# Gated cross-attention with routed experts: record scatters spread over four steps, a later routing wait on GpSimd, and the length mask as one TensorE product

**Profile.** How to read it: one execution, slowest core, us unless ns; L and a number is a source line. 1 busy time by engine, 2 the same in 40 slices (tenths; PEclk the granted TensorE clock), 3 DMA queues, 4 the chain that set the end, 5 groups by cost and what they waited for, 6 DMA issues and landing times.

```text
span 1021.0 us, 28199 instructions
## 1 busy us (share of the span) xinstructions
PE 929.7 (91%) x8690; PEld 694.3 (68%) x8691; DVE 698.6 (68%) x1796; ACT 550.4 (54%) x1575; POOL 629.5 (62%) x665
## 2 busy tenths in 40 slices
PE   6899999999999999999999998189999999999993
PEld 6678877777777777777777776146666666666662
DVE  6669899999999999999999978323333333333331
ACT  3567766666666766766766665034343343434331
POOL 2757667867777776776776774435545555555552
PEclk9899999999999999999999999589999999999997
DMA  6212231321221221321221221013333333333432
GB/s 220 60 34 67 68 79 32 77 69 30 77 68 31 80 65 33 84 58 36 81 58 48 58 59 39 26 34 62 56 51 57 57 58 55 56 58 52 62 53 26
DMA packets 94484, 60.58 MB, mean 59 GB/s; under 512 B 54699, under 2 KB 87171, under 8 KB 94435
## 3 DMA queue, kind: packets, MB, share of 16 engines
q1 hardware_dynamic: 78754, 41.25, 14.9%
q0 software_dynamic: 15680, 18.69, 11.4%
HBM read 36.57 MB, written 18.29 MB: 54 GB/s over the span
## 4 chain that ended last, share of the span: by engine, by line
DMA 28%; PE 24%; issue 17%; DVE 16%; ACT 9%; POOL 3%; SPq 1%; DVEq 1%; ACTq 1%; POOLq 0%
DMA out_dram<-o,pair 26%; PE bank L369 5%; PE bank L371 5%; PE bank L370 5%; ACT e L617 3%; PE bank L423 3%; DVE qp L809 3%; DVE nmx L757 2%; ACT oTh L624 2%; DVE vl L842 2%; PE bank L562 1%; PE bank L413 1%; PE bank L445 1%; PE bank L464 1%; POOL pair_list L1098 1%
## 5 line engine op out<-in xcount | busy, mean ns | idle before, releaser
L617 ACT ACTIVATE e<-bank,nmx 128x77 f32<-128x77 f32 x512 | 124.1, 329 | 145.4 <-DVE nmx L757 145.3
L1111 POOL DMA_INDIRECT out_dram<-o,pair x71 | 112.1, 1579 | 140.0 <-ACT o L708 87.2
L922 DVE TENSOR_TENSOR xTl<-bank,xTh 128x256 bf16<-128x256 f32 x71 | 30.2, 425 | 218.4 <-ACT xTh L692 218.4
L1061 POOL TENSOR_TENSOR qt<-qs,cst 128x256 f32<-128x256 f32 x128 | 97.1, 778 | 56.7 <-DVE tok L915 30.9
L692 ACT ACTIVATE xTh<-bank 128x256 f16<-128x256 f32 x71 | 27.2, 383 | 191.3 <-PE bank L531 191.3
L1073 POOL TENSOR_TENSOR ql<-qp,qh 128x512 bf16<-128x512 f32 x64 | 81.9, 1279 | 67.4 <-ACT qh L642 67.1
L423 PE MATMUL bank<-cst,e 128*77 128x128 f32 x512 | 84.7, 288 | 16.4 <-ACT e L617 16.4
L763 DVE TENSOR_TENSOR pTl<-bank,pTh 77x512 bf16<-77x512 f32 x128 | 86.8, 678 | 15.3 <-ACT pTh L609 15.2
L609 ACT ACTIVATE pTh<-bank 77x512 f16<-77x512 f32 x128 | 77.0, 601 | 36.3 <-PE bank L423 36.1
L1106 POOL DMA_INDIRECT xin<-xn_rows,pair x71 | 69.9, 984 | 38.2 <-issue 20.1
L369 PE MATMUL bank<-kbd,qh 128*128 128x308 f16 x256 | 76.2, 298 | 4.9 <-DMA kbd<-kst 3.6
(11 more groups left out here) (204 smaller groups left out, 3137.6 us busy)
## 6 DMA issues: line engine op xcount, KB each, us to landing
stage<-in_L_ffn_w_kernel_dram SPq DMA_DIRECT2D x32, 256.0 KB
kbd<-kst SPq DMA_DIRECT2D x128, 38.5 KB, 2.2
xin<-in_x_dram SPq DMA_DIRECT2D x16, 256.0 KB
stage<-in_L_ffn_wo_kernel_dram SPq DMA_DIRECT2D x16, 256.0 KB
xres<-in_x_dram SPq DMA_DIRECT2D x16, 256.0 KB
out_dram<-xres SPq DMA_DIRECT2D x16, 256.0 KB, 2.2
xn_rows<-xn SPq DMA_DIRECT2D x16, 256.0 KB, 2.4
cin<-in_ctx_dram SPq DMA_DIRECT2D x16, 77.0 KB
```

The lines of the kernel that those rows point to most:

```text
L617: last = nc.scalar.activation(e[:, j % 2, cols], bS[j % 2][:, cols], ACT.Exp, bias=nmx[:, j % 2, h:h + 1])
L1061: Q.tensor_tensor(qt2[:, a, :], qs[:, 1 - a, :], cst[:, col:col + S], ALU.mult).then_inc(s["qt2_done"], 1)
L1111: Q.indirect_dma_start(out, bass.IndirectOffsetOnAxis(pair[:, kk, 0:1], 0), yw[:, kk % 2, :], None, compute_op=ALU.add).then_inc(s["scatte ...
```

**Timings so far.**

- median of 3 runs: 1022.08 us (1022.07 to 1022.75)
- profiled execution: own time, span: 1023.14 us, 1021.0 us
- TensorE busy: 929.7 us (91%)
- VectorE busy: 698.6 us (68%)
- GpSimd busy: 629.5 us (62%)
- ScalarE busy: 550.4 us (54%)
- mean granted TensorE clock: 0.976 of full speed

**Task.**

```python
# x: (16, 256, 256), ctx: (16, 77, 256), lens: (16,)
q = rope((layer_norm(layernorm(x)) @ Wq + bq)); k = rope(layer_norm(ctx) @ Wk + bk); v = layer_norm(ctx) @ Wv + bv
scores = einsum('bhqd,bhkd->bhqk', q, k) / 8
scores = where(arange(77) < lens[:, None, None, None], scores, -inf)
x = x + tanh(g_xattn) * (softmax(scores) @ v @ Wo + bo)
h = layernorm(x)
w, idx = top_k(h @ gate, 2);  w = softmax(w)
x = x + tanh(g_ffn) * sum_n weight_n * ((silu(h @ w0[n]) * (h @ w1[n])) @ wo[n])
```

**Patch.** The mask row gets 128 partitions, with zeros in all but the first. In each step a single product, of all 128 partitions of ones and the mask broadcast over four heads, now opens the accumulation of the scores, ahead of the wait for queries and keys; before, four products of one partition closed it. On GpSimd, the four record scatters of an element stood in step 7, two ahead of the subtraction into ql and two at the step's end. Now one stands at the end of step 7 and one each at the end of steps 0, 1 and 2 that follow. The wait for the routing (route2), which opened step 7, now stands right ahead of the ql subtraction. The hardware loop starts one element later.

```diff
-        maskr = sb("maskr", [1, B, SK], bf16)
+        maskr = sb("maskr", [P, B, SK], bf16)
...
-        LOOP0, LOOP1 = 2, B - 2
+        LOOP0, LOOP1 = 3, B - 2
...
                 wait(pe, "exp_done", n - 1)
+                mrow = maskr[:, b, :] if isinstance(b, int) else maskr[:, bass.ds(b, 1), :].squeeze(1)
+                nc.tensor.matmul(dst, ones[:, :], mrow.unsqueeze(1).broadcast_to([P, HG, SK]), start=True, stop=False,
+                                 skip_group_check=True)
                 if t == 0:
                     wait(pe, "q_ready", b * G + g + 1)
                     wait(pe, "k_placed", (b * 2 + g // 2 + 1) * HG * 16)
                 cols = slice(t * P, (t + 1) * P)
-                mrow = maskr[0:1, b, :] if isinstance(b, int) else maskr[0:1, bass.ds(b, 1), :].squeeze(1)
                 for a in range(2):
                     last = mm3(pe, dst, qh[:, g, a, cols], ql[:, g, a, cols], kh[:, g // 2, g % 2, a, :], kl[:, g // 2, g % 2, a, :],
-                               a == 0, False, check=False)
-                for h in range(HG):
-                    last = nc.tensor.matmul(dst[:, h * SK:(h + 1) * SK], ones[0:1, :], mrow, start=False, stop=True,
-                                            skip_group_check=True)
+                               False, a == 1, check=False)
                 last.then_inc(s["scores_done"], 1)
...
+        RECORDS_AT = {7: (0,), 0: (1,), 1: (2,), 2: (3,)}
+
+        def records_due(b, j):
+            if j == 7 and has(b - 2):
+                return tuple(range(T * TOPK)) if isinstance(b, int) and b >= B else RECORDS_AT[7]
+            if j in (0, 1, 2) and has(b - 3) and not (isinstance(b, int) and b - 1 >= B):
+                return RECORDS_AT[j]
+            return ()
+
         def gpsimd_step(pool, b, j):
             Q = nc.gpsimd
-            if j == 7 and has(b - 2):
-                wait(pool, "route2", (b - 1) * NR2)
-
...
-            if j == 7 and has(b - 2):
-                store_records((0, 1))
             for g, rel in due(b, j, Q_AT, 3):
                 c = b + rel
+                if j == 7 and has(b - 2):
+                    wait(pool, "route2", (b - 1) * NR2)
                 wait(pool, "q_hi", c * G + g + 1)
                 Q.tensor_tensor(ql[:, g, :, :], qp[:, :, :], qh[:, g, :, :], ALU.subtract).then_inc(s["q_ready"], 1)
...
-            if j == 7 and has(b - 2):
-                store_records((2, 3))
+            if rows := records_due(b, j):
+                if j == 7 and not due(b, j, Q_AT, 3):
+                    wait(pool, "route2", (b - 1) * NR2)
+                store_records(rows)
```

More of the change, by code:

```diff
@@ L583, in _ @@
             pe.wait_ge(s["mask_ready"], 1)
-            pe.wait_ge(s["zeroed"], 7)
+            pe.wait_ge(s["zeroed"], 8)
             pe.wait_ge(s["const_ready"], 2)
@@ L736, in _ @@
             act.wait_ge(s["cx_ps"], 1)
-            run_steps(act, scalar_step, (LOOP0, 0))
+            run_steps(act, scalar_step, (2, 0))
             run_tiles(act, scalar_tile)
@@ L974, in _ @@
             dve.wait_ge(s["const_ready"], 2)
-            V.tensor_tensor(maskr[:, :, :], cst[0:1, C_K:C_K + SK].unsqueeze(1).broadcast_to([1, B, SK]),
+            dve.wait_ge(s["zeroed"], 6)
+            V.tensor_tensor(maskr[0:1, :, :], cst[0:1, C_K:C_K + SK].unsqueeze(1).broadcast_to([1, B, SK]),
                             lenf[:, :].unsqueeze(2).broadcast_to([1, B, SK]), ALU.is_ge).then_inc(s["const_ready"], 1)
             dve.wait_ge(s["const_ready"], 3)
-            V.tensor_scalar(maskr[:, :, :], maskr[:, :, :], NEG, None, ALU.mult).then_inc(s["mask_ready"], 1)
+            V.tensor_scalar(maskr[0:1, :, :], maskr[0:1, :, :], NEG, None, ALU.mult).then_inc(s["mask_ready"], 1)
             V.memset(run[:, :], 0.0).then_inc(s["const_ready"], 1)
@@ L1121, in _ @@
             Q.memset(mhalf[:, :], -0.5).then_inc(s["zeroed"], 1)
-            pool.wait_ge(s["zeroed"], 5)
+            Q.memset(maskr[:, :, :], 0.0).then_inc(s["zeroed"], 1)
+            pool.wait_ge(s["zeroed"], 6)
             for b, j in NORM0:
```

**After the run.** Change in run time: +0.79%.

The changed kernel takes 1030.97 us (median of 4 runs, 1030.05 to 1031.35), the kernel before 1022.08 us beside it: a ratio of 1.0079, with a 95% interval of 1.006 to 1.0098. It is 0.8% slower; 1008 us had been forecast.

The account below looks back on a forecast made before the run. TensorE (35.61 us) and VectorE (35.20 us), nearly full in each 37.7 us attention element, were taken as the limit in turns. Gains don't add: 1.0 us over about 14 elements, 14 us, gave 1008 us, range 996 to 1020 us.

Parts of the forecast that it names:

- TensorE's mask costs 0.21 us less a step: Attention scores on TensorE: one wide mask product costs 0.13 us and loses the gap, saving 0.21 us in each of 128 steps.
- Five of the eight mask stretches lie on the path, so that is 1.0 us an element: Attention stage: TensorE holds the chain of waits about half the time, so the mask saves about 1.0 us an element.
- VectorE's new slack lets TensorE's gain show: Attention stage: both engines nearly full, gains don't add; VectorE's slack mostly lets TensorE's show, 1.0 us over about 14 elements.
- With the scatters behind it, ql comes earlier and no longer holds VectorE's vv: GpSimd's ql subtraction comes some 2.3 us earlier, freeing VectorE's tiny vv: up to 1.1 us of VectorE an element.
- The spread adds no work, and the later wait frees GpSimd, which isn't on the path: GpSimd in the attention stage: spread record scatters add no work; the later routing wait frees an engine off the path.
- The way to end slower: GpSimd's moved operations meet others of VectorE's: Moved subtractions and rotary products stretch VectorE operations 1.4 us an element against 0.4 us gained: 1036 us; slower at 0.09.

**Why the prediction was wrong.**

The changed kernel took 1030.97 us where before took 1022.08; 1008 us had been forecast. The main cause is GpSimd's wait for VectorE's routing, which the change moved behind GpSimd's rotary product: with it alone put back, mask and spread kept, the kernel took 1017.14 us, 0.9969 of before (0.9952 to 0.9986), and one element of the attention stage 37.64 us in place of 38.66. The three parts of the change add up: an element took 37.73 us before, 37.75 with the mask alone, 37.64 with the mask and the spread scatters, and 38.66 with the moved wait as well.

What this wait did before is the point. The wait was idle time of GpSimd (2.4 us an element), during which VectorE did six small routing operations. With the wait moved, the rotary product runs beside the last four of them. Two of these, a cast and a product of a few elements, take 0.71 and 0.65 us in place of 0.16 each, ending with one rotary operation each. These 1.03 us an element are on the path, because VectorE is busy 35.2 of 37.7 us and in both kernels has some 2.5 us an element outside its operations. One element of the kernel before bears this out: a rotary sum of VectorE took 0.68 us in it, not 1.69, and the element 36.7 us, not 37.7.

Step by step:

- *TensorE's mask costs 0.21 us less a step.* Right: 0.20 us measured.
- *Five of the eight mask stretches lie on the path, so that is 1.0 us an element.* Wrong, and this is the step that made the forecast's 14 us. The five were counted over 40 us, which is more than an element; taken element by element, the chain of before holds two to four of the eight (2 in five of nine elements). And VectorE was as full there. With the mask alone changed, TensorE's busy time fell from 35.6 to 34.25 us an element, the element stayed at 37.75 us, and the kernel took 0.9984 of before (0.9966 to 1.0001). The saved time became a wait for the exponentials, which wait for VectorE's maxima. What it may be worth is some 3 us at the start of the stage, within the noise of the totals.
- *VectorE's new slack lets TensorE's gain show.* Wrong: the slack did not come. What vv gave back went into other operations, and even with the moved wait put back VectorE was busy 35.1 us an element, against 35.2 before. No run gave VectorE real slack, so what the mask would be worth beside it stays open.
- *With the scatters behind it, ql comes earlier and no longer holds VectorE's vv.* Right, with ql's gain smaller than forecast: vv fell from 1.28 to 0.17 us. The ql subtraction starts 2.5 us after VectorE's last routing operation in place of 4.3, so 1.8 us earlier and not 2.3.
- *The spread adds no work, and the later wait frees GpSimd, which isn't on the path.* Wrong in the second half. GpSimd itself is not on the path, but when it runs sets how long VectorE takes. Beside the 1.03 us of the moved wait, a cast of the routing (idxf) rose by 1.11, the normalisation of x by 0.35 and the rotary operations by some 0.3 us, while vv lost 1.11 and two other routing operations (oh and dlt) 0.91. That makes some 0.8 of the 0.88 us an element by which VectorE's busy time grew.
- *The way to end slower: GpSimd's moved operations meet others of VectorE's.* That is what happened. Its chance was put at 0.09, and the time at 1036 us. The net of 1.0 us an element came out near the measured 0.93 partly by luck: 1.4 us of stretching and 0.4 us of gain had been assumed, and some 2.8 and 2.0 us were measured.

That a VectorE operation can be held until a GpSimd operation ends was to be seen before: vv took 1.27 us from 299.95 beside GpSimd's ql (300.01 to 301.18), and 0.17 us elsewhere. The Trainium skill's page "SBUF — State Buffer", under Who interferes with whom, tells of an exclusive lock on a port pair that both engines share: casts and tensor-scalar operations on SBUF (in modes that use two ports), and operations of two SBUF tensors, can be held, and the loser is blocked rather than slowed. The traces agree: the two record operations (rec), vv, oh, xin and idxf are stretched, while pTl, which reads PSUM, takes 676 or 677 ns in all six kernels. For idxf the measurement goes further than one operation: it started at 314.88, met xres, whose span ends at 315.23, and ended at 316.36 with w0l, the next one. The record cast met two rotary operations just as close together and ended with the first; what decides between the two is not shown.

What is not settled: why the other holds fell where they did (idxf up, oh and dlt down). They come with the spread: with the mask and the spread but the wait in its old place they are the same (1.49, 0.19 and 0.18 us), and with the mask alone they are those of before. Which GpSimd operation meets which was read from the timelines and not isolated; with the scatters all in one step the holds moved again, at the same sum.

**What to carry to other kernels.**

Where VectorE is nearly full, GpSimd's schedule is part of VectorE's: before moving a wait of GpSimd earlier or later, list which short VectorE operations on SBUF tensors run during it, and price each at the length of the GpSimd operation that it will meet. Not all pay it: of the four operations beside the rotary product two were held, and two took 0.15 and 0.16 us, much as before. Two engines that are both some 94% busy and take turns in the chain of waits are not each half the limit; the 1.36 us less of TensorE's busy time an element bought nothing while VectorE stayed as full.

**What the runs showed of the hardware.**

A VectorE cast of 128x4 elements that took 0.16 us beside an idle GpSimd took 0.71 us beside a GpSimd product, and another 1.49 us (0.37 before), to the end of the second of two GpSimd operations. Starts in the trace do not tell which engine is held: with 0.01 us between the two, VectorE's qp took 1.69 us beside w1l at 1.15 in one element, and 0.68 us beside w1l at 1.70 in another; and vv, held for 1.27 us, started 0.06 us ahead of ql. GpSimd's indirect scatters showed no such hold: the normalisation of x took 0.41 us an operation (0.46 before) with scatters of some 1.0 us beside it, and 0.64 us where a rotary product stood in their place.
